# A ninth group with flat masks of its own in the even passes of a graph attention kernel

## The diff under test

Group 27 becomes a split group in every even pass from k = 2 on (six passes); so far the split groups were 1, 5, 9, ..., 29, eight in a pass. Everything else follows from this predicate: TensorE's shapes for the group, VectorE's xor, and which of the two flat buffers is used.

```diff
     def split(k, g):
 
-        return k >= 2 and g % 4 == 1
+        return k >= 2 and (g % 4 == 1 or k % 2 == 0 and g == 27)
```

## The computation

```python
h_prime = (x @ weight.T).reshape(n, heads, f_out)
alpha_src = jnp.sum(h_prime * att_src, axis=-1)
alpha_dst = jnp.sum(h_prime * att_dst, axis=-1)
C = alpha_src[None, :, :] + alpha_dst[:, None, :]
adj_t = adj_matrix.T[..., None]
tau = adj_t * jnp.exp(jnp.maximum(0.2 * C, C))
tau_sum = jnp.sum(tau, axis=1, keepdims=True)
att_weights = tau / tau_sum
z = jnp.einsum('mnh,nhf->mhf', adj_t * att_weights, h_prime)
x = layernorm(x + z.reshape(n, heads * f_out) + bias)
```

## The kernel as it stood

| What | Value |
| --- | --- |
| median of 3 runs (lowest to highest) | 1434.24 us (1430.62 to 1434.41) |
| the profiled execution: its own time, its span | 1439.39 us, 1437.6 us |
| busy: TensorE, VectorE, ScalarE | 1359.8, 1365.2, 1367.0 us (95% each) |
| xor for flat masks (L647) | 96 of 1437 ns each |
| the chain that ended last | PE 53%, ACT 37%, DMA 6%, DVE 2% |
| pass k = 6, 626.60 to 730.20 us: busy PE, DVE, ACT | 102.69, 102.18, 103.60 of 103.60 us |
| pass k = 7, 730.20 to 838.10 us: busy PE, DVE, ACT | 104.40, 101.86, 103.17 of 107.90 us |

### Profiler output for the unedited kernel

One profiled execution on the slowest core, in us unless ns is written; L12 is line 12 of the kernel. 1 busy time (PEld: TensorE's weight loads), 2 busy tenths in 40 slices (PEclk: granted clock), 3 DMA queues, 4 the chain that ended last, 5 costly groups with the idle time before them and its releaser, 6 DMA issues.

```text
span 1437.6 us, 59054 instructions
## 1 busy us (share of the span) xinstructions
PE 1359.8 (95%) x27532; PEld 1351.6 (94%) x27532; DVE 1365.2 (95%) x1700; ACT 1367.0 (95%) x1239; POOL 133.0 (9%) x136
## 2 busy tenths in 40 slices
PE   5776999999999999999999999999999999999996
PEld 5776989999999999999999999989999999999896
DVE  5999989989999999999999989999999999899996
ACT  3799999999999999999999999999999999999994
POOL 1100110100000200001000011000102001002000
PEclk9899999999999999999999999999999999999998
DMA  8993999538889458899267889277887276794200
GB/s 185 177 200 127 153 135 148 85 115 97 72 104 137 89 135 74 70 128 119 78 143 68 81 117 136 71 134 69 104 112 110 71 131 54 87 135 93 80 3 16
DMA packets 91069, 152.50 MB, mean 106 GB/s; under 512 B 3772, under 2 KB 78152, under 8 KB 90824
## 3 DMA queue, kind: packets, MB, share of 16 engines
q0 software_dynamic: 59136, 67.12, 52.8%
q1 hardware_dynamic: 31688, 81.61, 16.2%
HBM read 332.73 MB, written 17.31 MB: 243 GB/s over the span
## 4 chain that ended last, share of the span: by engine, by line
PE 53%; ACT 37%; DMA 6%; DVE 2%; issue 1%; SPq 0%; POOLq 0%; DVEq 0%; POOL 0%; ACTq 0%
ACT masks_raw L444 36%; PE psum L841 34%; PE psum L845 12%; PE psum L850 7%; DMA vals_dram<-vals 5%; DVE masks_raw L514 1%; DVE masks_raw L639 0%; DMA drow<-first_dst_scores_dram 0%; PE psum L810 0%; DVE stage L661 0%; ACT stage L452 0%; DMA vals<-in_xT_dram 0%; DVE flat L597 0%; ACT vals L430 0%; DVE bn L692 0%
## 5 line engine op out<-in xcount | busy, mean ns | idle before, releaser
L841 PE MATMUL psum<-vals,masks_raw 128*128 128x132 f16 (+1 forms) x16384 | 1338.0, 213 | 53.2 <-DVE masks_raw L639 29.9
L444 ACT ACTIVATE masks_raw<-drow,s_steep 128x1280 fp8e4<-128x1280 f32 (+2 forms) x1139 | 1327.6, 1264 | 10.2 <-PE psum L850 8.0
L841 PEld LDWEIGHTS psum<-vals,masks_raw 128*128 128x128 fp8e4 x16384 | 1182.6, 96 | 56.1 <-issue 34.0
L845 PE MATMUL psum<-vals,adj 128*128 128x132 f16 x5376 | 961.2, 221 | 1.3 <-issue 1.3
L639 DVE TENSOR_TENSOR masks_raw<-masks_raw,adj 128x2560 uint16<-128x2560 uint16 (+2 forms) x448 | 613.1, 1369 | 13.8 <-issue 13.5
L514 DVE TENSOR_SCALAR masks_raw<-drow,s_neg 128x1280 fp8e4<-128x1280 f32 (+2 forms) x653 | 524.0, 829 | 16.6 <-PE psum L850 12.9
L845 PEld LDWEIGHTS psum<-vals,adj 128*128 128x128 fp8e4 x5376 | 518.0, 96 | 3.4 <-issue 3.4
L850 PE MATMUL psum<-vals,flat 128*128 128x66 f16 x3712 | 234.6, 192 | 0.6 <-issue 0.6
L850 PEld LDWEIGHTS psum<-vals,flat 128*128 128x128 fp8e4 x3712 | 225.1, 96 | 0.7 <-issue 0.7
L389 POOL DMA_DIRECT2D adj<-in_adj_dram x112 | 93.2, 834 | 1171.9 <-PE psum L850 908.4
L850 PE MATMUL psum<-vals,adj 128*128 128x66 f16 x1920 | 190.2, 192 | 1.1 <-issue 1.1
(11 more groups left out here) (60 smaller groups left out, 150.3 us busy)
## 6 DMA issues: line engine op xcount, KB each, us to landing
adj<-in_adj_dram POOLq DMA_DIRECT2D x80, 640.0 KB, 11.0
vals<-vals_dram SPq DMA_DIRECT2D x48, 792.0 KB, 4.9
drow<-dst_scores_dram SPq DMA_DIRECT2D x10, 1280.0 KB, 9.4
vals_dram<-vals SPq DMA_DIRECT2D x16, 792.0 KB, 5.9
adj<-in_adj_dram POOLq DMA_DIRECT2D x16, 512.0 KB, 8.5
adj<-in_adj_dram POOLq DMA_DIRECT2D x16, 384.0 KB, 24.2
vals<-in_xT_dram SPq DMA_DIRECT2D x8, 512.0 KB, 6.7
x_res<-in_x_dram SPq DMA_DIRECT2D x5, 640.0 KB, 5.0
```

Source lines behind the costliest of these rows:

```text
L444: last = nc.scalar.activation(masks[:, i % RING, h, t, 0:width(k)], d[:, h], ACT.Sigmoid, scale=STEEP, bias=s_steep[:, n, hh:hh + 1], satu ...
L841: nc.tensor.matmul(psum[:, bank, o:o + w], masks[:, i % RING, h, t, js], vals[:, n, h, 0:w], start=n == 0 and o == 0, stop=False, skip_gro ...
L845: return nc.tensor.matmul(o, adj8[:, n, js], vals[:, n, :, VA:VT], start=False, stop=n == NT - 1, skip_group_check=True)
```

## On the chip

The edit hardly moved the run time (+0.24%).

The changed kernel takes 1438.31 us (median of 22 runs, 1430.72 to 1441.82) where the kernel before takes 1434.15 us (22 runs, 1430.62 to 1438.22): a ratio of 1.0024 with a 95% interval of 1.0015 to 1.0033, that is 2.2 to 4.7 us slower, 3.4 us at the ratio itself (the two medians lie 4.2 us apart).

What follows compares the result with a forecast made beforehand. The prediction took even passes to be bound by ScalarE and odd ones by TensorE, with VectorE's add delayed by the new xor. Its terms 4.4 + 1.2 + 0 gave 5.6 us more: 1439.5 us, range 1433 to 1444 us.

Steps and rivals of the forecast that it cites:

- ScalarE sets the end of an even pass, so what TensorE saves is lost: Even passes: the chain of waits runs through ScalarE up to the drain of the PSUM sums, so TensorE's saving gains nothing.
- TensorE would only wait longer for its banks: End of an even pass: the columns spared, at most 1.15 us a group, would become TensorE waiting for its PSUM banks.
- TensorE saves at most 1.15 us in a group: Changed group: four 66-column matmuls replace three of 132 columns, saving at most 0.06 us a block over 20 blocks.
- The add comes 1.40 - 0.31 = 1.09 us later: End of even passes: the new xor delays VectorE's add, so four passes (fifth to eleventh) cost 4 x 1.09 = 4.4 us.
- The thirteenth pass grows by 1.2 us: Thirteenth pass: it already ends on VectorE, with the xor of 1.23 us on the chain, so 1.2 us more.
- The third pass: saving and cost may cancel, 0: Third pass: it ends on TensorE, where the saving and the xor's cost may cancel, counted as 0.
- The sum, 5.6 us: Whole kernel: 4.4 us for fifth to eleventh pass, 1.2 us for the thirteenth, 0 for the third.
- The chance of 0.58 for slower by over 0.3%: Whole kernel: the likeliest of three outcomes, beside 0.33 for within 0.3% and 0.09 for faster by over 0.3%.
- The rival, idle time behind the new xor and TensorE's end setting the pass: Even passes: VectorE's sums come no later, 6 x 1.15 us saved, about 1427.5 us; faster by over 0.3% given 0.09.

## Afterwards

### Why the prediction was right, and too high

The main cause of the measured outcome, 1.0024 times the time of before, is that one more xor on VectorE delays its first add of the high sums at the end of an even pass, where it had little time to spare. That add lets TensorE begin the next pass. It came 0.78 to 0.91 us later in the fifth, seventh, ninth and eleventh pass and 1.12 us later in the thirteenth, 4.5 us together. With this xor alone, and TensorE's shapes as before, the kernel was 0.42% slower; with TensorE's split shapes alone, and no xor, it was 0.16% faster. The whole change with the adds moved ahead of the two VectorE operations directly before them (a xor and an and of the next pass, which both kernels have) was 0.23% faster than the kernel before; the same move without the change did nothing (0.9992, 0.9979 to 1.0005).

- *ScalarE sets the end of an even pass, so what TensorE saves is lost.* Right for the even passes from the fifth on. With TensorE's split shapes alone they stayed at 103.60 to 103.62 us (the thirteenth at 85.94), and TensorE's wait for the first add grew from 4.6 to 8.4 us over four passes. When VectorE waited over 3 us for ScalarE there, the pass was 103.60 us as well.
- *TensorE would only wait longer for its banks.* This step left out a price. With the change the wait reached 2.25 us, and behind three of four such waits TensorE's granted clock was 0.50 (1.2 GHz) for the next 3 us; before the change the waits at these four ends were at most 1.46 us, and no such stretch followed them. Odd passes without unexplained idle time on TensorE took 105.54 to 105.58 us where they began so and 103.94 to 104.32 us where they did not, so a stretch costs 1.2 to 1.6 us.
- *TensorE saves at most 1.15 us in a group* (1.13 us by the figures given for it). Right as a bound; the four waits put it at 0.95 us, and TensorE's busy time in such a pass falls by 0.8 to 0.9 us.
- *The add comes 1.40 - 0.31 = 1.09 us later.* Right in kind and 0.25 us too high: 0.84 us as the mean of four passes, so the term was 4.4 us and measured 3.37 us. The 0.31 us of waiting ahead of the add was read at one end only; at the four ends it is 0.42, 0.31, 0.40 and 0.54 us. And an operation that follows without a pause starts 0.08 us before the row ahead of it ends (rows of 1.48 us, 1.40 us apart), so the add had 0.08 us more to spare than its wait shows. 1.40 us less the wait and less 0.08 us gives 0.90, 1.01, 0.92 and 0.78 us; measured are 0.89, 0.79, 0.91 and 0.78. Only the seventh pass falls short: VectorE's comparisons there were busy for 39.01 us instead of 39.29, for which no run gives the reason.
- *The thirteenth pass grows by 1.2 us.* Right: 1.12 us. The xor's row there is 1.23 us, but the next operation starts 1.13 us after it.
- *The third pass: saving and cost may cancel, 0.* This step failed. VectorE had two waits behind the new xor there, 0.96 us for TensorE and 1.21 us for ScalarE ahead of its first add; with the change the first was gone and the second 0.84 us. So the cost vanished and the saving stood: the pass, which had ended on TensorE, became 0.8 to 1.0 us shorter with TensorE's split shapes, with the xor or without.
- The sum, 5.6 us, was 3.37 + 1.12 - 0.9 = 3.6 us in the even passes, and 3.4 us by the ratio. That these two agree is in part luck, since the even passes are not all that changed: three stretches at half the clock, 3.9 us in the odd passes of the profiled executions, are missing from it, and so is whatever makes up for them.
- The predicted 1439.5 us stands beside 1438.31 us (1434.24 + 5.6 would be 1439.8; no reason is given for the rest). The chance of 0.58 for slower by over 0.3% rested on the sum that was too high, and the measured 0.24% falls under "within 0.3%".
- *The rival, idle time behind the new xor and TensorE's end setting the pass:* it holds for the third pass alone.

What stays open: the odd passes take between 103.9 and 108.6 us, differently in each profiled execution. The lower clock explains part of that; the rest is TensorE's idle time for which the profile shows no releaser. Over the whole span this idle time is 10.5 us before, 3.1 us after, 8.7 us with the xor alone, 5.1 us with TensorE's split shapes alone, 5.5 us with the change and the adds moved, and 5.4 us with the move alone. What it waits for was not looked for, and single executions do not tell whether the change has a part in it. By the even passes and the clock the change should cost some 7 us, an estimate from these rows (4.5 - 0.9, and up to 3.9 for the clock), where 3.4 us were measured. TensorE's split shapes alone came out 0.6 to 4.0 us faster although two stretches of its profiled execution were at half the clock, and the change with the adds moved 1.7 to 4.7 us faster, at least 0.8 us more than the third pass gives. With the xor alone (3.9 to 8.3 us slower) the same account fits. So the three kernels in which TensorE's work shrinks run faster than their even passes and their clock explain, and the cause of that is not shown.

### What to carry to other kernels

When three engines are 95% busy, ask at each hand-over which of them arrives last, and by how much the next one is behind: here VectorE waited 0.3 to 0.5 us for ScalarE, and an operation of 1.4 us turned the order. In the even passes that ScalarE ends, what TensorE saved was a longer wait. Such a wait is not free either: behind seven of the nine waits of 2.2 to 2.5 us at the ends of these passes, in three kernels, TensorE's granted clock was 0.50 in the 3 us looked at. An operation added to an engine with idle time still costs if it stands in program order ahead of the one result that others wait for, unless enough of that idle time lies between the two; moving the result two operations earlier gave all of it back. For effects of 0.2% compare the lengths of single stages between two fixed events: the even passes here repeat to 0.02 us before and 0.14 us after, while the span of the profiled execution after was 1.8 us below that of before, though the kernel is 3.4 us slower. And add up all stages, also those that look unchanged: a sum of some of them that fits the total can do so by luck.

The Trainium skill, "Perfetto Trace Analysis", section "Optimization Strategy", says that in some kernels the most-contended engine changes over time, from regime to regime. This case agrees: the even passes end on ScalarE (103.60 of 103.60 us busy), the odd ones on TensorE (ScalarE's last copy waits 1.0 us for its sums), and the shares of the whole span (all 95%) show neither.

### What was not expected of the hardware

VectorE's operations follow each other faster than their rows are long: an and or xor over 128x2560 16-bit elements has rows of 1.48 us, but the next operation starts 1.40 us after it (714.86 to 716.26 before the change, 727.46 to 728.86 after), so the distance, not the row, is the price of one more operation. The Trainium skill, "VectorE: DVE Perf Modes", section "The DRAIN you can't avoid", says that the next operation does not start until the pipeline is empty, and adds that one that is not held starts earlier. The rows here agree with the addition: the start lies 0.08 us ahead of the recorded end.
